# Unread products on TensorE at the start, and another order of the layer normalisation around the first choices

## What was changed

TensorE's program gets products of a tile of zeros into a bank that nobody reads before it is overwritten: 15 ahead of everything, and 4, 2, 2, 4 and 8 around the four groups of transposes and the first logits. VectorE takes the statistics of the next group in two portions around a group's normalisation, and it no longer multiplies Wqkv by gamma and rounds it ahead of the choices: ScalarE does both, later, and VectorE's subtraction of the rounded part comes after the first half's slots. ScalarE's square roots, normalisations and copies of the transposes take another order.

```diff
+        busy = sb("busy", [P, 512], BF16)
...
             root(0)
+            normalise(0)
             root(1)
-            normalise(0)
-            root(2)
             normalise(1)
             transposed(0)
+            transposed(1)
+            root(2)
+            normalise(2)
             root(3)
-            normalise(2)
-            transposed(1)
             normalise(3)
             upper_w1(0)
             upper_transposed(0)
...
             gap_power(0)
             transposed(3)
+            act.wait_ge(small_in, 16 * 5)
+            nc.scalar.activation(wqkv_g, wqkv_sb[:, :], ACT.Copy, scale=gamma_sb[:, 0:1]).then_inc(wqkv_g_ready, 1)
+            act.wait_ge(wqkv_g_ready, 1)
+            nc.scalar.activation(wqkv_hi[:, :], wqkv_g, ACT.Copy).then_inc(wqkv_hi_ready, 1)
...
+            nc.vector.memset(busy[:], 0.0).then_inc(busy_ready, 1)
...
-            def statistics(g):
-                dve.wait_ge(x_in[g], 16)
-                for t in range(g * GROUP, (g + 1) * GROUP):
+            def statistics(tiles):
+                if tiles[0] % GROUP == 0:
+                    dve.wait_ge(x_in[tiles[0] // GROUP], 16)
+                for t in tiles:
                     ins = nc.vector.bn_stats(stats[:, t, :], xs[:, t, :])
-                link(ins)
-                for t in range(g * GROUP, (g + 1) * GROUP):
-                    ins = nc.vector.bn_aggr(mv[:, t, :], stats[:, t, :])
-                ins.then_inc(mv_ready, 1)
+                if tiles[-1] % GROUP == GROUP - 1:
+                    g = tiles[-1] // GROUP
+                    link(ins)
+                    for t in range(g * GROUP, (g + 1) * GROUP):
+                        ins = nc.vector.bn_aggr(mv[:, t, :], stats[:, t, :])
+                    ins.then_inc(mv_ready, 1)
...
-            statistics(0)
-            statistics(1)
+            statistics(range(0, 4))
+            statistics(range(4, 6))
             normalise(0)
-            statistics(2)
-            normalise(1)
-
+            statistics(range(6, 8))
             dve.wait_ge(small_in, 16 * 5)
             nc.vector.tensor_copy(beta_cols, beta_sb[:, 0:1].broadcast_to((P, P))).then_inc(wsmall_ready, 1)
-            statistics(3)
+            normalise(1)
+            statistics(range(8, 12))
+            statistics(range(12, 14))
             normalise(2)
+            statistics(range(14, 16))
             normalise(3)
...
-            link(nc.vector.tensor_scalar(wqkv_g, wqkv_sb[:, :], gamma_sb[:, 0:1], None, ALU.mult))
-            link(nc.vector.tensor_copy(wqkv_hi[:, :], wqkv_g))
-            nc.vector.tensor_tensor(wqkv_lo[:, :], wqkv_g, wqkv_hi[:, :].bitcast(F32),
-                                    ALU.subtract).then_inc(wsmall_ready, 1)
...
             early_hidden(0, 0)
+            dve.wait_ge(wqkv_hi_ready, 1)
+            nc.vector.tensor_tensor(wqkv_lo[:, :], wqkv_g, wqkv_hi[:, :].bitcast(F32),
+                                    ALU.subtract).then_inc(wqkv_lo_ready, 1)
...
+            def stay_busy(n):
+
+                for _ in range(n):
+                    nc.tensor.matmul(bank_h[2][:, :], busy[:, 0:P], busy[:, :], start=True, stop=True)
+
+            pe.wait_ge(busy_ready, 1)
+            stay_busy(15)
             pe.wait_ge(ident_ready, 1)
             transpose_group(0)
+            stay_busy(4)
             transpose_group(1)
+            stay_busy(2)
             pe.wait_ge(wsmall_ready, 1)
             logits_group(0)
             logits_group(1)
+            stay_busy(2)
             transpose_group(2)
+            stay_busy(4)
             transpose_group(3)
+            stay_busy(8)
...
-            pe.wait_ge(wsmall_ready, 2)
+            pe.wait_ge(wqkv_lo_ready, 1)
```

## The program it belongs to

```python
def layer(x, gamma, beta, Wqkv, Wout, Wg, W1, W2):      # x: 2 x 1024 x 128, float32
    xn = _layernorm(x)
    # attention branch: a second layer norm (gamma, beta), then linear attention over 16 heads
    q, k, v = split_heads(layer_norm(xn, gamma, beta) @ Wqkv)
    q, k = elu(q) + 1, elu(k) + 1
    att = (q @ (k.T @ v)) / (q @ k.sum() + 1e-6)
    # expert branch: 8 experts, each token goes to its 2 best, 640 places for each expert
    gates, experts = softmax(top_k(xn @ Wg.T, 2))
    position = running count of each expert's tokens     # dropped from place 640 on
    y = sum over a token's kept choices of gate * (gelu(h_in) * h_gate) @ W2[e],  (h_in, h_gate) = xn @ W1[e]
    return x + (xn + att @ Wout) + y
```

## The kernel as it stood

| what | us |
|---|---|
| time, median of 3 runs (lowest to highest) | 136.92 (136.78 to 140.89) |
| profiled execution, its own time | 138.64 |
| profiled execution, span | 136.9 |
| TensorE busy | 105.7 (77%) |
| VectorE busy | 94.8 (69%) |
| GpSimd busy | 73.5 (54%) |
| ScalarE busy | 70.4 (51%) |
| share of the chain that ended last: x_slots scatters, line 443 | 22% |

### Profiler output for the unedited kernel

The page is one execution under the profiler, slowest core; times in us unless marked ns, Lnnn a source line. Parts: engine busy times, 40 slices in busy tenths (PEclk is TensorE's granted clock), DMA queues, the critical chain, the costliest instruction groups (busy, mean ns, idle before and its releaser), DMA issues.

```text
span 136.9 us, 2314 instructions
## 1 busy us (share of the span) xinstructions
PE 105.7 (77%) x705; PEld 97.6 (71%) x705; DVE 94.8 (69%) x294; ACT 70.4 (51%) x172; POOL 73.5 (54%) x92
## 2 busy tenths in 40 slices
PE   0038989999999967989498899999999999850000
PEld 0028769778999857978398799999999999650000
DVE  0599788868499985883327976667768864794670
ACT  0458974137599853537404557777675565500000
POOL 7700705787777777773000418778777777772000
PEclk9999999999999999999959999999999999999555
DMA  3999999999931111111892001111111118967786
GB/s 91 277 335 393 392 368 320 350 332 285 289 106 63 46 61 41 61 61 43 276 362 80 19 19 38 57 43 58 60 43 58 58 38 242 305 226 217 268 284 190
DMA packets 22844, 23.45 MB, mean 171 GB/s; under 512 B 2304, under 2 KB 16896, under 8 KB 22832
## 3 DMA queue, kind: packets, MB, share of 16 engines
q1 hardware_dynamic: 19968, 18.51, 42.1%
q0 software_dynamic: 2144, 4.53, 9.7%
q10 hardware_dynamic: 720, 0.27, 1.1%
HBM read 11.09 MB, written 12.20 MB: 170 GB/s over the span
## 4 chain that ended last, share of the span: by engine, by line
PE 35%; POOL 25%; DMA 13%; DVE 11%; issue 10%; ACT 2%; POOLq 1%; SPq 1%; DVEq 0%; ACTq 0%
POOL x_slots L443 22%; PE bank_y L1171 7%; PE bank_a L1171 6%; PE bank_h L943 6%; PE bank_h L945 6%; PE bank_h L944 6%; DMA qT<-y_last 3%; DMA y_last<-rows,target_i 3%; POOL y_last L456 3%; DMA xs<-in_x 3%; PE bank_x L1129 3%; PE bank_y L964 2%; DMA rows<-x_slots 2%; DVE stats L648 2%; DMA x_slots<-xa,slot_i 2%
## 5 line engine op out<-in xcount | busy, mean ns | idle before, releaser
L443 POOL DMA_INDIRECT x_slots<-xa,slot_i x32 | 31.8, 994 | 14.3 <-issue 9.5
L456 POOL DMA_INDIRECT y_rows<-rows,target_i x25 | 24.2, 969 | 23.8 <-ACT rows L604 18.0
L910 DVE TENSOR_TENSOR hid<-gelu,bank_h 128x256 f32<-128x256 f32 (+2 forms) x32 | 16.4, 511 | 14.4 <-ACT gelu L619 14.4
L619 ACT ACTIVATE gelu<-bank_h 128x256 f32<-128x256 f32 (+2 forms) x32 | 14.7, 460 | 13.5 <-PE bank_h L945 12.8
L943 PE MATMUL bank_h<-xg_hi,w_lo 128*128 128x256 f32 (+1 forms) x56 | 19.8, 353 | 0.8 <-DVE xg_lo L864 0.8
L945 PE MATMUL bank_h<-xg_hi,w_hi 128*128 128x256 f32 (+1 forms) x56 | 17.5, 312 | 0.0
L944 PE MATMUL bank_h<-xg_lo,w_hi 128*128 128x256 f32 (+1 forms) x56 | 17.4, 312 | 0.0
L1171 PE MATMUL bank_a<-w_sb,hid 128*128 128x128 f32 x96 | 12.1, 276 | 1.4 <-DVE hid L910 1.4
L1171 PEld LDWEIGHTS bank_a<-w_sb,hid 128*128 128x128 f32 x96 | 11.4, 191 | 1.8 <-DVE hid L910 1.8
L943 PEld LDWEIGHTS bank_h<-xg_hi,w_lo 128*128 128x128 f32 x56 | 10.9, 194 | 1.4 <-DVE xg_lo L864 1.4
L456 POOL DMA_INDIRECT y_last<-rows,target_i x10 | 9.9, 989 | 3.0 <-issue 2.4
(11 more groups left out here) (166 smaller groups left out, 257.0 us busy)
## 6 DMA issues: line engine op xcount, KB each, us to landing
x_slots<-vacant SPq DMA_DIRECT2D x7, 340.0 KB, 7.4
rows<-x_slots SPq DMA_DIRECT2D x7, 340.0 KB, 5.8
w_raw<-in_w SPq DMA_DIRECT2D x4, 512.0 KB, 9.7
y_rows<-zeros SPq DMA_DIRECT2D x2, 1024.0 KB, 13.0
y_last<-zeros SPq DMA_DIRECT2D x2, 1024.0 KB, 10.9
expo<-y_rows SPq DMA_DIRECT2D x8, 256.0 KB, 5.0
xs<-in_x SPq DMA_DIRECT2D x4, 256.0 KB, 4.8
pre<-y_last SPq DMA_DIRECT2D x4, 256.0 KB, 4.0
```

The lines of the kernel that those rows point to most:

```text
L443: nc.gpsimd.indirect_dma_start(x_slots, bass.IndirectOffsetOnAxis(ap=slot_i[:, k, t:t + 1], axis=0), xa[:, t, :], None,).then_inc(rows_out ...
L456: nc.gpsimd.indirect_dma_start(y_rows if last < 0 else y_last[last], bass.IndirectOffsetOnAxis(ap=target_i[:, n:n + 1], axis=0), rows[:, n ...
L619: nc.scalar.activation(gelu[i % 2][:, 0:cols], bank_h[2 * c][:, 0:cols], ACT.Gelu).then_inc(gelu_ready, 1)
L910: nc.vector.tensor_tensor(hid[s % 2][:, c, 0:cols], gelu[i % 2][:, 0:cols], bank_h[2 * c + 1][:, 0:cols], ALU.mult).then_inc(hid_ready, 1)
```

## Timing with the edit

The edit cost 1.7% of the run time.

| | kernel before | changed kernel |
|---|---|---|
| time, median (lowest to highest), us | 138.48 (136.78 to 141.84, 10 runs) | 142.18 (138.91 to 145.72, 10 runs) |
| profiled execution, its own time, us | 138.64 | 138.1 |
| profiled execution, span, us | 136.9 | 136.4 |
| VectorE busy, us | 94.8 | 95.1 |
| GpSimd busy, us | 73.5 | 74.7 |

The changed kernel takes 1.017 of the time before, 95% interval 1.009 to 1.025. The ratio leaves out the slow runs of either kernel, those more than about 1.5% above its fastest, of which the changed kernel had more, so its median lies further off than the ratio. The first profiled run of the changed kernel is the fastest of all that were taken of it; a more typical one is shown under the first experiment.

The account below looks back on a forecast made before the run. GpSimd's 32 scatters were taken to bound the kernel up to 62 us. With 0.4 us gained at the first scatter and at most as much again from a warmer TensorE, 136.92 - 0.6 = 136.3 us, range 134.9 to 137.5.

Parts of the forecast that it names:

- TensorE's pace: Early TensorE work: unread products lift half pace, logits 3.30 to about 1.7 us, transposes save 0.5, logits end near 12.7.
- Little of it reaches the scatter: Before the first scatter: of 2.3 us gained at the logits, 0.7 reaches the choices' start and 0.4 the first scatter.
- The scatters' spacing: GpSimd's 32 scatters, up to 62 us: they follow 1.27 us apart, so the gain is what moves the first, at 21.83.
- Half pace as the way to slower: Between groups 0 and 1: TensorE stays slow, four 0.43 us products delay by 1 us, 137.9 us; over 2% slower 0.05.

Follow-up runs that it names:

- the first experiment: The changed kernel run again without further change, against the kernel before: 141.01 us beside 138.27 us, ratio 1.0169 (1.0075 to 1.0264).

## Looking back

### Why the prediction was wrong

**The outcome.** Forecast were 136.3 us, 0.6 us less than before, and a range of 134.9 to 137.5; the changed kernel takes 1.7% more than before, and the medians were 142.18 against 138.48 us. Of the 5.9 us between forecast and median, 1.6 lie in the starting point: the forecast began at 136.92 us, the median of three runs, and ten runs of the same kernel gave 138.48. The main cause of the rest is that the stage of 32 scatters, each a transfer that GpSimd issues, ends later, and the new order does that even alone: without the products of zeros the kernel was 1.85% slower, at granted clocks like those of before, and in its profiled run the last scatter ended at 65.37 us instead of 63.08. In a typical profiled run of the changed kernel (141.51 us) it ended at 65.10: 0.42 us from a later start and 1.60 us because the 32 scatters took 42.85 us instead of 41.25. Of the run's other 0.95 us the ten scatters of the last two experts' results, held in the same way, account for all (13.79 us instead of 12.63). In all five profiled runs of the new order with the counts of the first choices where the change has them the 32 scatters took 41.81 to 42.85 us, and 41.25 to 41.65 in the three of the old order. This is what the traces show; no run takes the hold alone away and gives the time back.

**TensorE's pace, right.** The prediction took it that the products would lift the early half pace. In the first profiled run of the changed kernel group 1's transposes fell from 1.09 to 0.64 us and the logits from 3.50 to 1.85.

**Little of it reaches the scatter, right, and the size was off.** The prediction let VectorE's start of the first choices move from 15.13 to 14.4 us; it was 14.54. It let part of these 0.7 us be given back, leaving 0.4, because VectorE's small instructions wait for GpSimd's two subtractions, which follow ScalarE's last normalisation, put 0.6 us later. That normalisation came 0.86 us later and the subtractions 0.88 and 0.85, and all of the gain was given back: VectorE's `chosen` ended with GpSimd's first and `gap` with its second subtraction, 1.12 and 0.62 us instead of 0.93 and 0.17. In the best run the first scatter gained 0.01 us.

**The scatters' spacing, wrong, and the step that cost the forecast.** The prediction let 32 scatters follow 1.27 us apart whatever the change does, and so counted only where the first one starts. A scatter of 0.97 us takes 1.08 to 1.41 when it starts while VectorE runs an instruction on two SBUF tensors. Not counting the first scatter, which takes 1.34 us in every run, VectorE's subtractions of xT and its `elu` instructions (part of the elu of q and k) fall on the starts of eight scatters in the typical run of the changed kernel, and of two in the run before. One of them is tied to the change directly: VectorE's subtraction of the rounded part of Wqkv, now behind the first half's slots, moves a subtraction of xT from 22.83 us to 23.34, onto the start of the second scatter, which took 1.28 to 1.34 us in all five profiled runs of the new order with the counts where the change has them, and 0.97 in the other six. The Trainium skill, page GPSIMD Engine Reference, section Specifications, says that GpSimd's SBUF interfaces are shared with VectorE and contend with VectorE instructions that have two SBUF inputs. The trace agrees: 0.97 us against 1.08 to 1.41. Since an `elu` comes every 1.39 us and a scatter every 1.27, a scatter that is held falls into step with the next `elu`, and up to six are held in a row. Whether they meet there is in part luck: in the kernel before the `elu` instructions began only 0.2 to 0.4 us behind the scatters' starts.

**The order has a new wait, not seen.** The wait for the small weights moved ahead of group 1's normalisation. The last of them landed at 7.6 to 9.5 us over all profiled runs, and where the changed kernel waited for it the first scatter followed it: 21.82 us when it landed at 8.31, 22.25 when at 8.74.

**Half pace as the way to slower, right in kind and wrong in place.** The prediction feared that TensorE stays at half pace and the four products between groups 0 and 1 delay the rest. It was those behind the first logits: with the products added to the old order, the granted clock fell to half from about 15 to 18 us, the last eight took 2.1 us ahead of the counts, and the first scatter started at 23.00 us instead of 21.83; that kernel was 1.36% slower. The Trainium skill, page TensorE: Matmul & The Clock Gate, Part 1, says that the window by which the clock is set runs freely and does not start anew with a kernel, so that the moment of a change differs from run to run. That fits: the last eight products ran at full pace, 1.89 us, in both profiled runs of the changed kernel.

**What stays open.** With the counts of the first choices put ahead of expert 0's first product, the last eight products of zeros left out and the weights waited for later, the scatters started at 21.65 us and ended at 62.95 in the profiled run, and the timed runs were still 1.7% over. That profiled run (140.56 us) lost its time behind the scatters: the last one's landing took 4.05 us, not 2.30, and why is not known. So late scatters are not the whole cause. A kernel that differs only behind the scatters had them end at 64.41 us, so the hold comes and goes between runs of the same program, but how often it does so in the timed runs was not seen. The routed steps, which take the rows that were read back through their experts, take 1.6 us more when TensorE begins them at half clock, which happened in runs of both kernels; filling TensorE's wait ahead of them with products of zeros made the kernel before 0.66% slower, and with the changed kernel no gain was seen. The stretch from the first scatter of the last two experts' results to the end varied between 25.1 and 28.1 us over all kernels. The traces show where: its ten scatters took 12.6 to 14.3 us, the landing of the last one 3.7 to 6.7, and what follows 9.3 to 9.7. What lengthens a landing stays open.

### What to carry to other kernels

When a chain of GpSimd transfers bounds a kernel, look at what VectorE runs at the start of each one, and not at the first start alone: moving VectorE's two-tensor instructions can cost more than an earlier start gains. Products that only keep TensorE busy stand in its queue like any other work, so none should stand ahead of the instruction that the chain waits for. When moving a wait for a load forward, read from the trace when that load lands, and in how many microseconds that differs between runs.

### What the runs showed of the hardware that was not expected

- A scatter of 0.97 us took 1.08 to 1.41 us when VectorE had started an instruction of 0.68 us on two SBUF tensors up to 0.45 us before it, and 0.97 when VectorE started 0.2 us after it. In the typical run of the changed kernel each held scatter ended 1.46 to 1.53 us after VectorE's instruction began. An instruction of 0.69 us with one operand in PSUM, started 0.11 us before a scatter, left it at 0.97. The hold goes the other way as well: VectorE's 64-column `chosen` took 1.1 us instead of 0.23 while GpSimd subtracted.
- The granted clock in the rows reads 1.00 in the first 20 us of the kernel before, where four transposes take 1.09 us, and of the changed kernel, where they take 0.63. There, the durations tell the pace and the clock column does not.
- After the 15 products at the start TensorE was at full pace in every profiled run that had them. In four of these eight runs the granted clock fell to half for 3 to 7 us between 12 and 20 us although TensorE was working; in two others, without the last eight products, it fell after TensorE had stood idle for 3.7 us from 15.3 us on, and stayed at half until about 28 us.
